# A graph layer's norm and edge stages in one program, with its hot tiles counted in fewer iterations

**Profiler page.** One profiled execution on the slowest core, in us unless ns is written; L12 is line 12 of the kernel. 1 busy time (PEld: TensorE's weight loads), 2 busy tenths in 40 slices (PEclk: granted clock), 3 DMA queues, 4 the chain that ended last, 5 costly groups with the idle time before them and its releaser, 6 DMA issues. The chain is left out here.

```text
span 2669.8 us, 32999 instructions
## 1 busy us (share of the span) xinstructions
PE 1724.4 (65%) x9167; PEld 1049.2 (39%) x9168; DVE 1470.8 (55%) x4306; ACT 688.2 (26%) x1087; POOL 1732.9 (65%) x1716
## 2 busy tenths in 40 slices
PE   0045555645566646776677677785663889989984
PEld 0022223323333323333333333344552565656663
DVE  7867642455522563245522642325883866758885
ACT  6620000100000100120002010124663546455542
POOL 1067777777777777777776777501554667668866
PEclk9977667867887877887888788996565989989997
DMA  7634457544466345743464356304754022220230
GB/s 233 215 94 120 121 177 231 157 121 127 139 217 204 115 121 176 233 142 105 152 211 137 104 168 198 107 14 132 220 190 149 18 85 77 95 80 30 85 98 13
DMA packets 202984, 361.17 MB, mean 135 GB/s; under 512 B 63573, under 2 KB 127403, under 8 KB 202790
## 3 DMA queue, kind: packets, MB, share of 16 engines
q0 software_dynamic: 70464, 185.02, 23.3%
q1 hardware_dynamic: 130182, 172.61, 20.0%
q10 hardware_dynamic: 2144, 1.05, 0.1%
HBM read 291.08 MB, written 75.58 MB: 137 GB/s over the span
## 5 line engine op out<-in xcount | busy, mean ns | idle before, releaser
L735 POOL DMA_INDIRECT e_got<-table,e_idx x1240 | 1185.0, 956 | 427.8 <-issue 367.6
L797 PE MATMUL e_sums<-e_got,e_hot 128*128 128x256 f16 x1920 | 359.7, 367 | 423.6 <-DMA e_got<-table,e_idx 385.1
L797 PEld LDWEIGHTS e_sums<-e_got,e_hot 128*128 128x128 f16 x1920 | 239.5, 129 | 557.6 <-DMA e_got<-table,e_idx 428.3
L974 DVE SCALAR_TENSOR_TENSOR nodes<-e_sums,above,nodes 128x256 f32 (+1 forms) x161 | 77.6, 482 | 591.8 <-PE e_sums L797 430.6
L1629 POOL TENSOR_TENSOR x_midl<-x_midf,x_midh 128x512 f16<-128x512 f32 x200 | 293.4, 1494 | 99.2 <-ACT x_midh L1748 95.1
L902 ACT ACTIVATE e_hT<-e_up 128x1024 f32<-128x1024 f32 (+1 forms) x25 | 25.2, 1006 | 1193.0 <-PE e_up L846 1193.0
L1038 DVE TENSOR_TENSOR counts<-counts,e_tally 128x490 f32 x220 | 159.7, 726 | 169.3 <-PE e_tally L825 111.1
L825 PE MATMUL e_tally<-w2f 128*128 128x490 f16 x328 | 114.9, 468 | 164.2 <-DVE w2f L1027 162.3
L1705 PE MATMUL x_down<-x_w2h,x_midh 128*128 128x256 f16 x736 | 205.9, 280 | 19.1 <-DVE x_yb L1848 12.2
L1705 PE MATMUL x_down<-x_w2l,x_midh 128*128 128x256 f16 x736 | 205.9, 280 | 0.0
L1705 PE MATMUL x_down<-x_w2h,x_midl 128*128 128x256 f16 x736 | 205.8, 280 | 0.0
(11 more groups left out here) (214 smaller groups left out, 2861.9 us busy)
## 6 DMA issues: line engine op xcount, KB each, us to landing
w1f<-table SPq DMA_DIRECT2D x120, 512.0 KB, 4.3
e_got<-table,e_idx POOLq DMA_INDIRECT x1240, 2.8
slot_rows<-e_zero SPq DMA_DIRECT2D x64, 268.0 KB, 3.3
x_row<-slot_rows SPq DMA_DIRECT2D x32, 536.0 KB, 7.3
table<-n_pair SPq DMA_DIRECT2D x25, 512.0 KB, 3.0
counts<-in_x SPq DMA_DIRECT2D x24, 512.0 KB, 4.7
r_xin<-in_x SPq DMA_DIRECT2D x24, 512.0 KB, 5.1
out<-r_row SPq DMA_DIRECT2D x24, 512.0 KB, 3.2
```

The lines of the kernel that those rows point to most:

```text
L735: pool.indirect_dma_start(got[:, r, t, :], None, table.rearrange("p h d -> (p h) d"), bass.IndirectOffsetOnAxis(ap=idx[:, r, t:t + 1], axi ...
L797: ins = nc.tensor.matmul(sums[:, place, 0:D], hot[:, place, t, :], got[:, r, t, half * D:(half + 1) * D], start=(t == 0 and half == 0), st ...
```

**Timings so far.**

| | us |
|---|---|
| median of three runs | 2673.18 (2666.62 to 2674.58) |
| profiled execution, its own time | 2671.44 |
| its span | 2669.8 |
| GpSimd busy | 1732.9 (65%) |
| TensorE (PE) busy | 1724.4 (65%) |
| Vector (DVE) busy | 1470.8 (55%) |
| Scalar (ACT) busy | 688.2 (26%) |
| gathers `e_got<-table,e_idx`, 1240 of them: busy | 1185.0 |
| idle before them on GpSimd | 427.8 |

**Computes.**

```python
x = x + gnn(layernorm(x), src, dst, eps, W1, b1, W2, b2, gamma, beta)
x = x + ffn(layernorm(x), gate_w, gate_b, w1, b1, w2, b2)

def gnn(node_feats, src, dst, ...):        # N = 12500 nodes, D = 256, 200000 edges, dst sorted
    neigh = segment_sum(node_feats[src], dst, num_segments=n)
    h = (1.0 + eps) * node_feats + neigh
    h = relu(h @ W1 + b1) @ W2 + b2        # 256 -> 512 -> 256
    mean, var over the nodes; return (h - mean) * rsqrt(var + 1e-5) * gamma + beta

def ffn(h, ...):                           # 8 experts, top 1, capacity 1.25 N / 8
    route by argmax(softmax(h @ gate_w + gate_b)), gather into slots,
    relu(slots @ w1 + b1) @ w2 + b2, back to the nodes, times the probability
```

**Modification.** The norm's engine programs are returned as functions and run at the head of the edge stage's block, so that no barrier stands between the two stages. The part of the plan that stood in the last five quads of the norm (windows, words, columns) runs on Vector behind the walk over the quads, and a semaphore says when it is made. The indices and the first 24 gathers start when the table is stored and do not wait for the plan, nor for the scaling of the nodes. The weights W1 and W2 are loaded when the plan is made, as the plan uses their tiles as scratch. The tiles of the units 1 to 4 are counted in 5, 4, 4 and 3 iterations where there were 8, 6, 5 and 4. The table AT of the quads is new, and goes by the group, not by the iteration. Scalar scales 17 quads of nodes and Vector 8, where it was 12 and 13.

```diff
-UNIT_TILES = ((24, 24, 24, 24, 16, 16, 16), (8,) * 8, (8,) * 6, (8,) * 5, (8,) * 4)
+UNIT_TILES = ((24, 24, 24, 24, 16, 16, 16), (14, 14, 12, 12, 12), (12,) * 4, (10,) * 4, (11, 11, 10))
-AT = {2: (10, 2), 3: (14, 2), 4: (17, 2), 5: (19, 2), 6: (22, 2), 7: (24, 2), 8: (27, 2), 9: (29, 2), 10: (31, 2),
-      11: (33, 2), 12: (35, 2), 13: (36, 2), 14: (38, 2), 15: (40, 2), 16: (41, 2), 17: (43, 2), 18: (45, 2),
-      19: (46, 2), 20: (48, 2), 21: (49, 2), 0: (50, 0), 22: (50, 2), 1: (51, 0), 23: (51, 2)}
+AT = {2: (9, 2), 3: (13, 1), 4: (16, 1), 5: (19, 1), 6: (21, 2), 7: (24, 0), 8: (26, 1), 9: (28, 2), 10: (30, 2),
+      11: (32, 2), 12: (34, 1), 13: (36, 0), 14: (38, 0), 15: (39, 2), 16: (41, 0), 17: (42, 2), 0: (43, 1),
+      18: (44, 1), 19: (45, 2), 1: (46, 1), 20: (47, 0), 21: (48, 1), 22: (49, 2), 23: (51, 0)}
 def closed_before(group):
-    return max([0] + [QN * (q + 1) for q, (it, _) in AT.items() if it <= group // RG])
+    return max([0] + [QN * (q + 1) for q, (it, r) in AT.items() if it * RG + r <= group])
...
# stage_norm, Vector
                 if q == 4:
                     sources()
-                if q == NQ - R5:
-                    windows()
-                if q == NQ - R5 + 1:
-                    words()
-                if q == NQ - R5 + 2:
-                    columns()
             walk(dve, [(stat, 0), (norm, 1), (low, 2), (ranges, 0)], NQ, R5)
+            windows()
+            words()
+            columns()
             dve.wait_ge(s_rng, link[0])
+            dve.sem_inc(s_plan, 1)
...
# stage_edges
-        OWN = NQ // 2
+        OWN = 17
-            parts = (0, 0, 1, 2) if n in SPREAD else (0, 1, 2, 3)
+            parts = (0, 0, 1, 2) if n in SPREAD or n == 0 else (0, 1, 2, 3)
             def _(sp):
+                norm.sync(sp)
+                for r in range(RG):
+                    indices(0, r)
+                sp.wait_ge(norm.s_plan, 1)
                 with sp.If(general_rounds(sp) > 0):
...
             def _(pool):
+                norm.gpsimd(pool)
+                pool.wait_ge(norm.s_kept, 32)
                 nc.gpsimd.memset(zero[:, :], 0.0).then_inc(s_zero, 1)
+                for r in range(RG):
+                    pool.wait_ge(s_idx[r], 16)
+                    gather(r)
+                pool.wait_ge(norm.s_plan, 1)
                 with pool.If(general_rounds(pool) > 0):
...
-                pool.wait_ge(s_sum, 1)
-                for r in range(RG):
-                    pool.wait_ge(s_idx[r], 16)
-                    gather(r)
                 with pool.Fori(0, SINGLE // RG):
...
             def _(pe):
-                pe.wait_ge(s_zero, 1)
+                pe.wait_ge(norm.s_plan, 1)
+                pe.wait_ge(norm.s_id, 2)
...
             def _(act):
-                act.dma_start(W1s[:, :, :], W1.rearrange("(k p) f -> p k f", p=P)).then_inc(s_w, 16)
-                act.dma_start(W2s[:, :, :], W2.rearrange("(k p) f -> p k f", p=P)).then_inc(s_w, 16)
+                norm.scalar(act)
+                act.wait_ge(norm.s_lo, NQ)
+                act.wait_ge(norm.s_self, 1)
                 for q in range(OWN):
                     nc.scalar.activation(nodes[:, q, :], nodes[:, q, :], ACT.Identity,
                                          scale=plan.selfs[:, 0:1]).then_inc(s_own, 1)
...
+                act.wait_ge(norm.s_plan, 1)
+                act.dma_start(W1s[:, :, :], W1.rearrange("(k p) f -> p k f", p=P)).then_inc(s_w, 16)
+                act.dma_start(W2s[:, :, :], W2.rearrange("(k p) f -> p k f", p=P)).then_inc(s_w, 16)
                 blank(0)
...
             def _(dve):
+                norm.vector(dve)
...
+                dve.wait_ge(norm.s_kept, 32)
                 dve.wait_ge(s_own, OWN)
                 dve.wait_ge(s_own2, NQ - OWN)
...
-                def quad(q):
+                def quad(q, turns):
                     k = ORDER.index(q)
                     if k > 0:
                         measure(ORDER[k - 1])
+                    dve.wait_ge(s_add, turns)
                     nc.vector.tensor_scalar(hrow.rearrange("p t d -> p (t d)"), nodes[:, q, :], 1.0, None,
                                             ALU.mult).then_inc(s_hrow, 1)
```

More of the change, by code:

```diff
@@ L205, in kernel_program @@
                 b2s = lend("b2s", [P, DK], F32)
[L206 to L209, removed]
+                with ExitStack() as signals:
+                    norm = stage_norm(nc, signals, x, src, dst, src_tail, dst_tail, eps, b1, b2, gamma, beta, table,
+                                      rows_of, targets, ident, epsc, nodes, plan, w1f, w2f, W1s, W2s, b1s, b2s, gam, bet)
+                    stage_edges(nc, norm, table, rows_of, targets, buf, ident, nodes, plan, stats, w1f, w2f, W1, W2, W1s,
+                                W2s, b1s, b2s)
             stage_route(nc, x, gate_w, gate_b, buf, out, ident, epsc, nodes, stats, gam, bet, w1, xb1, w2,
@@ L239, with stage_norm @@
     counts: object
+@dataclass
+class Norm:
+    sync: object
+    gpsimd: object
+    scalar: object
+    vector: object
+    s_tab: object
+    s_kept: object
+    s_lo: object
+    s_self: object
+    s_plan: object
+    s_id: object
 def flat32(tensor):
     return tensor[:, :, :].rearrange("p a b -> p (a b)")
-def stage_norm(nc, x, src, dst, src_tail, dst_tail, eps, W1, b1, W2, b2, gamma, beta, table, rows_of, targets,
+def stage_norm(nc, signals, x, src, dst, src_tail, dst_tail, eps, b1, b2, gamma, beta, table, rows_of, targets,
                ident, epsc, nodes, plan, w1f, w2f, W1s, W2s, b1s, b2s, gam, bet):
@@ L252, in sem @@
         def sem(name):
-            return ctx.enter_context(nc.semaphore(name))
+            return signals.enter_context(nc.semaphore(name))
         xin = flat32(plan.counts).bitcast(F32)[:, 0:R5 * QT * D].rearrange("p (r t d) -> p r t d", r=R5, t=QT)
@@ L297, in stage_norm @@
         s_ends, s_most, s_rng, s_rows, s_kept = sem("n_ends_s"), sem("n_most_s"), sem("n_rng"), sem("n_rows"), sem("n_kept")
+        s_plan = sem("n_plan")
         def quad_rows(q):
             return nodes[:, at(q), :].rearrange("p a (t d) -> p (a t) d", d=D)
[L302 to L343, removed]
[L344 to L580 removed]
@@ L583, in stage_edges, with norm_sync, load, store @@
-def stage_edges(nc, table, rows_of, targets, buf, ident, nodes, plan, stats, w1f, w2f, W1, W2, W1s, W2s, b1s,
+        def norm_sync(sp):
+            def load(q, j, rnd):
+                if not (isinstance(rnd, int) and rnd == 0):
+                    sp.wait_ge(s_xn, q - R5 + 1)
+                if isinstance(q, int) and q == NQ - 1:
+                    sp.dma_start(xin[:, j, 0, :], x[q * QN:q * QN + P, :]).then_inc(s_x[j], 16)
+                    sp.dma_start(xin[0:N - q * QN - P, j, 1, :], x[q * QN + P:N, :]).then_inc(s_x[j], 16)
+                else:
+                    sp.dma_start(xin[:, j, :, :],
+                                 x[at(q, QN), :].rearrange("(t p) d -> p t d", p=P)).then_inc(s_x[j], 16)
+            def store(q, j, rnd):
+                sp.wait_ge(s_lo, q + 1)
+                sp.dma_start(table[:, at(q, QT), :], pair[:, j, :, :]).then_inc(s_tab[j], 16)
+            sp.dma_start(epsb[:, :], eps.unsqueeze(0).broadcast_to((P, 1))).then_inc(s_eps, 16)
+            for q in range(2):
+                load(q, q, 0)
+            sp.wait_ge(s_pad, 2)
+            sp.dma_start(dsti[:, 0:EFULL], dst).then_inc(s_dst, 16)
+            sp.dma_start(dsti[0:ETAIL, EFULL:EFULL + 1], dst_tail).then_inc(s_dst, 16)
+            sp.dma_start(src_all[:, 0:EFULL], src).then_inc(s_src, 16)
+            sp.dma_start(src_all[0:ETAIL, EFULL:EFULL + 1], src_tail).then_inc(s_src, 16)
+            for q in range(2, R5):
+                load(q, q, 0)
+            for it in range(1, NQ // R5 - 1):
+                for j in range(R5):
+                    store(it * R5 + j - R5, j, it - 1)
+                    load(it * R5 + j, j, it)
+            sp.wait_ge(s_dst, 32)
+            sp.dma_start(targets, dsti).then_inc(s_kept, 16)
+            sp.wait_ge(s_rows, 1)
+            sp.dma_start(rows_of, row_no[:, :]).then_inc(s_kept, 16)
+            for q in range(NQ - R5, NQ):
+                store(q - R5, q % R5, q // R5 - 1)
+                load(q, q % R5, q // R5)
+            for q in range(NQ - R5, NQ):
+                store(q, q % R5, q // R5)
+            for j in range(R5):
+                sp.wait_ge(s_tab[j], 16 * (NQ // R5))
+            sp.wait_ge(s_kept, 32)
@@ new lines, in norm_gpsimd @@
+        def norm_gpsimd(pool):
+            nc.gpsimd.memset(src_all[:, EFULL:EP], 0).then_inc(s_pad, 1)
+            nc.gpsimd.memset(dsti[:, EFULL:EP], PAD_DST).then_inc(s_pad, 1)
+            nc.gpsimd.memset(epsl[:, :], EPS / X_SCALE**2).then_inc(s_epsc, 1)
+            nc.gpsimd.memset(epsc[:, :], EPS).then_inc(s_const, 1)
+            nc.gpsimd.memset(ident[:, :], 0.0).then_inc(s_id, 1)
+            for a, b, least in BOUNDS:
+                nc.gpsimd.memset(bound[:, a:b], float(least)).then_inc(s_const, 1)
```

(84 more changed lines are left out.)

299 lines of the change are left out of this document (149 added, 150 removed).

**Predicted.** The prediction took GpSimd's 1240 serial gathers to set the kernel between the norm's end and the last quads, with gains at both ends. 27 + 42 + 20 = 89 us, less 5, gives 84: 2589 us, range 2567 to 2622.

**Effect.** New time over old: 0.9683, so faster.

The changed kernel takes 2587.34 us (median of 4 runs, 2585.09 to 2589.41) against 2673.43 us before (2666.62 to 2674.58). The ratio is 0.9683, with a 95% interval of 0.9664 to 0.9701: 86.1 us or 3.2% less.

What follows compares the result with a forecast made beforehand.

Steps and rivals of the forecast that it cites:

- The pace of the gathers stays: GpSimd's 1240 gathers, one after another between the norm's end and the last quads, keep their count and 1.263 us each.
- The front, 27 us: Before the first gather: plan moved behind the walk, last store issued near 111, gathers near 118 instead of 145.4; 27 us gained.
- Behind the last gather, 42 us: Last gather to last quad's transposes: quads 0 and 1 move ahead, only quad 23 and last group stay; 67 becomes about 25.
- The waits between, 20 us less: TensorE's late release of buffers, 31.8 us of waiting from the same pile of quads and pieces, loses some 20 us.
- 5 us taken back for the loads of W1 and W2 and for denser counting: Loss set against the gains: W1 and W2 loads waiting behind the plan, and denser counting on Vector, cost 5 us.
- The way to the slower side: Iterations 36 to 49: crowded quads and counts hold up group releases; 110 us of new stalls, about 2700 us; slower 0.03.

**Why the prediction was right, and which step missed.**

The forecast was 2589 us, and 2587.34 us were measured. Its sum was 27 us at the front, 42 us behind the last gather and 20 us of waits between, with 5 us taken back: 84 us. The main cause of the 86.1 us is the order of work around an unchanged chain of 1240 gathers. The schedule (tiles of the units and table of quads) put alone into the kernel before gave 59.5 us, the merge of the two programs alone gave 25.3 us, and the two sum to 84.8. In the trace the first gather starts 28.8 us earlier, the stretch from the first gather to the last is 12.2 us shorter, and what is left of the edges behind the last gather is 40.2 us shorter.

**The pace of the gathers stays.** Right: 946 ns and 947 ns at the median, and 1.25 us from one to the next when nothing is waited for.

**The front, 27 us, with gathers from about 118.** Right: the first gather moved from 145.4 to 116.6 us, 28.8 us earlier, and the merge alone took 25.3 us off the kernel. The forecast had the last store issued near 111 and the plan made behind it without holding up the 25th gather. The trace shows the last half ready at 110.63 + 1.23 = 111.9, and the first group on TensorE at 139.6, before the 24 gathers ahead were issued. With the plan alone put back inside the norm the first gather stood at 132.6: 16.0 us are the plan's place, 12.8 us the end of the block and the scaling together. In time the kernel with the plan put back took 2597.26 us, 9.9 us more, and the two intervals of the ratio overlap.

**Overlap of gathers and Vector work.** The first 24 gathers now run beside Vector's plan, and before they ran beside its one-hots. They take 1.338 us each from start to start, and 1.319 us before: 24 x 0.019 = 0.5 us for the lot. The Trainium skill warns of this overlap in the page "SBUF — State Buffer", section "Who interferes with whom": a Vector instruction in a two-port mode keeps GpSimd off the port pair they share, so that DMAs issued from GpSimd lack their descriptors. If the trace has such a cost it is small: where nothing is waited for a gather takes 1.25 us from start to start, so the first 24 are 2.1 us slower than that now and 1.7 us before. That Vector's work is the reason was not tested.

**Behind the last gather, 42 us.** The size was right: 67.0 us became 26.8, which is 40.2 us. The step that failed is the reason given for it: that the earlier end of the units moves quads 0 and 1 ahead, and that this leaves only quad 23. Three full quads stood behind the last gather, 22, 1 and 23. Quad 0 was not one of them; it stood ahead of the last gathers and held them up. Quad 22 left by the new table, which has it at the third group of iteration 49 and not of 50, and owes nothing to the units. That the size came out is in part luck: two of the three quads left, as forecast, but one of the two was another quad and left by another part of the change. With quads 0 and 1 put back alone the kernel took 2619.37 us, 32.0 us more. The last transposes then stood 54.6 us behind the last gather: 12.4 of the 40.2 us are not theirs, and 27.8 are. With the old units, the new table for the other quads, and quads 0 and 1 late, it took 2617.98 us, 28.1 us below the kernel with the merge alone (2646.05 us). The forecast had credited nearly all of the schedule's gain to the first of these two; it is about 32 us by quads 0 and 1 and about 28 us by the other quads (26 by the ratios to the kernel before).

**The waits between, 20 us less, with 5 us taken back for the loads of W1 and W2 and for denser counting.** The mechanism was right, and 12.2 us stand where these two terms make 15. TensorE's late releases of buffers fell from 31.8 to 13.0 us, which is 18.8 of the 20. They fell at the end: from iteration 50 to the last gather 71.4 us became 48.8, where before two gathers had waited 4.51 and 18.10 us for TensorE. The term taken back was too small. The gathers of iterations 36 to 49 took 438.7 us where they took 430.3, and those of the first 36 iterations 1097.2 where they took 1095.2: 10.4 us for the 5. The loads of W1 and W2 have no share that shows: they start at 127.91 us of the span, and the first quad's transposes come at 432.9. Denser counting has one. With quads 0 and 1 at the end and the new table for the others, the new units in place of the old cost 8.2 us in iterations 36 to 49 (435.0 and 426.8) and gave 8.8 us back behind them (61.2 and 70.0). With the new units and the old table the waits of gathers for the sums were 45.1 us and the kernel took 2648.45 us, as much as the merge alone (2646.05 us), though the late waits had fallen from 35.1 to 19.4 us; in the changed kernel the waits for the sums are 10.3 us.

By kinds of wait the 12.2 us are, but for rounding, 18.8 us less for TensorE's release, 1.0 less for the sums and 1.4 less between instructions, against 5.7 us more for indices (2.1 us before; 37.3 now, of which 29.5 are ahead of the very first gather) and 3.4 us more in the gathers' own time (1185.0 to 1188.4). The indices come on the queue of SyncE, behind the loads of the table's pieces, which wait for TensorE: that order is in the program; that it made these waits was not tested.

**The way to the slower side** was a jam by the quads crowded into iterations 36 to 49, with 110 us of new stalls. Over exactly these 336 gathers it came to 8.4 us net. The windows view of after has them in its first line and the rest of the gathers in its second (busy time and count of PE, PEld, DVE, ACT, POOL, then granted clock, DMA share, GB/s):

```profile
1213.73:1652.42 438.69, 315.48 (x1272) 166.69 (x1272) 172.68 (x623) 62.19 (x90) 321.22 (x336) 0.89 0.45 135
1652.42:1701.25 48.83, 34.30 (x172) 20.85 (x173) 19.36 (x81) 5.04 (x7) 36.95 (x40) 0.88 0.39 104
```

The same two stretches of before:

```profile
1240.52:1670.79 430.27, 308.60 (x1274) 161.19 (x1274) 180.89 (x640) 52.08 (x76) 319.47 (x337) 0.88 0.52 158
1670.79:1742.22 71.43, 54.16 (x210) 28.54 (x210) 25.01 (x89) 10.07 (x14) 37.55 (x40) 0.89 0.35 101
```

The path's own figures were counted too high: the new table has 12 quads in these iterations, not 13, and no iteration there counts more than 11 tiles (those with 12 one-tile counts are 20 to 23). At half of 17.4 us a quad that would be 104 us, and it is far from the 8.4 measured all the same.

**What to carry to other kernels.**

Where one engine issues a fixed chain at a fixed pace (here 1240 gathers at 1.25 us), the time is the chain's start, plus its waits, plus what is left when it ends; each of the three is read from the trace by itself, and here the two halves of the change added (25.3 and 59.5 us alone, 86.1 together). Look for work that stands ahead of the chain's first link without being needed by it, and for whole jobs that stand behind its last one: list those jobs by name from the written order before crediting them to a part of the change. Here packing one kind of work closer paid only through what it permitted to move; with the table of the other work left as it was, the waits for the sums rose from 15.4 to 45.1 us and the time stayed.

**What the runs showed of the hardware.**

The gathers that GpSimd issues took 1.338 us each, from start to start, for the first 24, beside 16 us of small Vector instructions. In the kernel before it was 1.319 us beside Vector's one-hots, and 1.25 us is what they take later when nothing is waited for; no run shows what makes the first ones slower. TensorE's granted clock did not move with the new order: over the same 336 gathers, iterations 36 to 49, its mean was 0.88 of full speed before and 0.89 after.
